# Attention behind a mixture of experts on one Trainium2 core: row maxima three head groups ahead of their exponentials

## The chip, the cores and the metric

The kernel runs on one core of a Trainium2 chip. The metric is device microseconds of one execution. Engines are named as in the profile: TensorE (PE, with its weight loads as PEld), VectorE (DVE), ScalarE (ACT), GpSimd (POOL) and SyncE (SP), which here only issues transfers.

## What is computed

For x of 4 batches with 512 positions of width 256, in float32:

```
xn = layernorm(x)
x  = x + attention(xn) + ffn(xn)        # ffn: 32 experts, top 6 of them, and a shared one

# attention: 16 heads of 16, rotary embedding on q and k, causal
scores = einsum('bhqd,bhkd->bhqk', q, k) / sqrt(16)
scores = where(causal, scores, -inf)
out    = softmax(scores) @ v            # per head, then @ Wo.T
```

## The kernel before

The program has four blocks in a row: routing, the dense products (q, k, v and the shared expert), a loop over 127 tiles of expert slots, and `attention_block`, which the change is in. It begins at about 519 us. It works on 16 groups of 4 heads, 4 groups for each batch (`G`, `GPB`, `NG`); group g belongs to batch g // 4. I call one turn of its main loop step g. Steps 16 to 18 only finish.

For a group the following is done.

- **Maxima.** `max_unit` computes scores with queries on the partitions in 11 units of up to 512 columns (L1134 and the causal mask L1136), and VectorE takes each row's maximum out of one of three banks (L1307). `turn_max` turns the 128 x 16 maxima on TensorE (L1185). `part1` negates them on ScalarE into `negm` (L1268), and `split_max` makes three bf16 parts of them on VectorE (L1313 to L1318). SyncE's `max_rows` stores `negm` to DRAM (L1059), waits for that (`m_out`) and reads it back into three rows of the q tile (L1062), which adds to the semaphore `m_in`. `negm` is a single buffer: `part1` waits until `m_out` tells that the rows of the group before have been stored.
- **Exponentials.** `exp_unit` computes scores again, with keys on the partitions and the three rows subtracting the maximum inside the matmul (L1155, with the mask L1157), in 10 units that alternate between two banks; ScalarE takes the exponentials (L1254, L1257). The first unit of a group waits for `m_in`.
- **Values.** One step later `pv` multiplies them with v and a column of ones (L1167), `turn_o` turns the result (L1177), and two steps later `normalise` divides it. Once for each batch, in the step with g % 4 = 1 and the next one (r = 1 and r = 2 in the code), its output is turned and projected with Wo (L1196, L1207).

In the same steps VectorE adds the experts' outputs to tile t = g of 128 tokens (`add_experts`, L1331). The six rows of each token are gathered by GpSimd (L1107), whose gathers for tile t start near the end of step t - 2, and the tile's starting value `base` is read by SyncE (L1054). Both are double buffered; the first addition of a tile waits for both.

The order on each engine is written by hand. `LEAD` says how many groups the maxima are ahead: in step g the units of group g + LEAD alternate with the exponentials of group g, and in the same step group g + LEAD - 1 is turned, negated and split at unit 3 to 4, so its store goes out in step g. Ahead of the loop come the maxima of LEAD groups. q and k are loaded one batch at a time into two buffers, in two halves of 12 transfers of 128 KB (`load_qk`, L1050). SyncE issues everything in one queue: the halves of batch 1 behind the row maxima of groups 0 and 1, the others behind those that are sent in steps 2, 4, 6 and 8. From step 14 on, where no maxima are left, the exponentials use five banks in place of two.

Of the kernel before, what the change touches and what calls it, by code (L numbers as in the profile page):

```python
# [21 lines left out]
KD = D // P  # L22
# [10 lines left out]
ROWS = len(QPART) * HD  # L33
HT_AT = 14
assert (E - HT_AT) * KD * M >= NT * HC * P and all((2 * t + 2 - HT_AT) * KD * M <= (t + 1) * HC * P for t in range(NT - 1))
G = 4
GPB = HEADS // G
# [82 lines left out]
def operand_loads(qk_parts, q, k, b, half):  # L120

    for i, (qpart, kpart) in enumerate(zip(QPART, KPART)):
        rows = slice(HD * i, HD * (i + 1))
        for dst, part, chunk in ((q, qpart, half), (k, kpart, KD + half)):
            yield (dst[rows, HEADS // KD * half:HEADS // KD * (half + 1)],
                   qk_parts[part, chunk, :, SEQ * b:SEQ * (b + 1)].rearrange("(h d) t -> d h t", d=HD))
# [7 lines left out]
def wait(eng, sem, n):  # L134

    if isinstance(n, int) and n <= 0:
        return
    eng.wait_ge(sem, n)


def ffn_attention_program(nc, A, out):
# [20 lines left out]
    with ExitStack() as whole:  # L162
# [13 lines left out]
        with ExitStack() as ffn:  # L176
# [14 lines left out]
            with ExitStack() as dense:  # L191
# [4 lines left out]
                dense_block(nc, shared)  # L196
            expert_block(nc, shared)
        attention_block(nc, shared)


# [765 lines left out]
def attention_block(nc, shared):  # L966
# [1 line left out]


    bank, ident, slot, topw = shared.bank, shared.ident, shared.slot, shared.topw  # L970
    LEAD = 2
    WIDE = [SEQ - P * j for j in range(TPB)]
    AT = [0, SEQ, 2 * SEQ, 2 * SEQ - WIDE[3]]
    PT_N = sum(WIDE)
    BUFS = 2
# [14 lines left out]
    A, out, max_dram = shared.A, shared.out, shared.max_dram  # L990

    with ExitStack() as ctx:
        def sb(name, shape, dt=F32):
            return ctx.enter_context(nc.sbuf_tensor(name, shape, dt))

        def sem(name):
            return ctx.enter_context(nc.semaphore(name))

        qs = [shared.q_first, sb("q_second", [ROWS + 3, HEADS, SEQ], BF16)]
# [22 lines left out]
        vpad_zero, vpad_ready = sem("vpad_zero"), sem("vpad_ready")  # L1022
        s_done, s_read = sem("s_done"), sem("s_read")
        m_turned, m_part1, m_rest, m_part2, m_part3, m_out = (sem(f"m_{s}") for s in ("turned", "part1", "rest", "part2", "part3", "out"))
        m_in = [sem(f"m_in{i}") for i in range(2)]
        st_done, exp_done = sem("st_done"), sem("exp_done")
        pv_done, oT_ready, o_turned, recip_ready, attn_ready = (sem(s) for s in ("pv_done", "oT_ready", "o_turned", "recip_ready", "attn_ready"))
        a_turned, aT_ready, wo_done, added = (sem(s) for s in ("a_turned", "aT_ready", "wo_done", "added"))
# [6 lines left out]
        def exp_bank(g, n):  # L1035


            m = n - NS * (NG - LEAD)
            if m < 0:
                return bST[n % 2], n - 1  # L1040
            return (bST + bS)[m % 5], n - 1 if m < 2 else n - 4 if m >= 5 else 0

        @block.sync
        def _(sp):
            def load_qk(b, half):
                if b >= BUFS:

                    sp.wait_ge(st_done, NS * (GPB * (b - BUFS) + GPB // 2 * (half + 1)))
                for dst, src in operand_loads(shared.qk_parts, qs[b % BUFS], ks[b % BUFS], b, half):
                    sp.dma_start(dst, src).then_inc(qk_in[b][half], 16)  # L1050

            def load_base(t):
                wait(sp, combined, t - 1)
                sp.dma_start(base[:, t % 2, :], shared.shared_y[t * P:(t + 1) * P, :]).then_inc(base_in[t % 2], 16)  # L1054

            def max_rows(g):

                sp.wait_ge(m_part3, g + 1)
                sp.dma_start(max_dram[g].rearrange("a h (c t) -> (h c) a t", t=P), negm[:]).then_inc(m_out, 16)  # L1059
                sp.wait_ge(m_out, 16 * (g + 1))  # L1060
                h0 = G * (g % GPB)
                sp.dma_start(qs[(g // GPB) % BUFS][ROWS:ROWS + 3, h0:h0 + G], max_dram[g]).then_inc(m_in[g % 2], 16)  # L1062

            def load_v(b):
                sp.dma_start(vraw[:, b], shared.v_dram[SEQ * b:SEQ * (b + 1), :].rearrange("(j p) n -> p j n", p=P)).then_inc(v_in[b], 16)


            load_base(0)
            load_base(1)
            load_v(0)  # L1070
            sp.wait_ge(ones_made, 1)
            sp.dma_start(ks[1][ROWS:ROWS + 3], ks[0][ROWS:ROWS + 3]).then_inc(ones_in, 16)
            for g in range(LEAD):
                max_rows(g)
                load_qk(1, g)
            sp.dma_start(w_o[:], A["woT"].rearrange("(p k) n -> p k n", k=KD)).then_inc(wo_in, 16)
            for k in range(2, NT):

                load_base(k)
                if k % GPB == 2 and k // GPB + 1 < BATCH:  # L1080
                    load_v(k // GPB + 1)
                if k - 2 + LEAD < NG:
                    max_rows(k - 2 + LEAD)

                if k % GPB == 3 and (k + 5) // GPB < BATCH:
                    load_qk((k + 5) // GPB, 0)
                if k % GPB == 1 and k > GPB and (k + 3) // GPB < BATCH:
                    load_qk((k + 3) // GPB, 1)
            sp.wait_ge(stored, 32 * BATCH)
# [31 lines left out]
        def _(pe):  # L1121
# [18 lines left out]
            def exp_unit(g, u):  # L1140

                b, n = g // GPB, NS * g + u
                if u == 0:
                    pe.wait_ge(m_in[g % 2], 16 * (g // 2 + 1))
                    if g == 0:
                        pe.wait_ge(ones_made, 1)
                    if g == GPB:
                        pe.wait_ge(ones_in, 16)
                bk, used = exp_bank(g, n)
                wait(pe, exp_done, used)  # L1150
                if g == NG - LEAD and 2 <= u < 5:
                    pe.wait_ge(s_read, NM * NG)
                for h, j, col in SUNITS[u]:
                    hh = G * (g % GPB) + h
                    pe.matmul(bk[:, col:col + WIDE[j]], ks[b % BUFS][:, hh, j * P:(j + 1) * P],  # L1155
                              qs[b % BUFS][:, hh, j * P:SEQ], start=True, stop=True)
                    mm = pe.matmul(bk[:, col:col + P], ident16[:], futureT16[:], start=False, stop=True, skip_group_check=True)  # L1157
                mm.then_inc(st_done, 1)
# [52 lines left out]

            for g in range(LEAD):
                for u in range(NM):
# [3 lines left out]
            for g in range(NG + 3):  # L1217
                b, r = g // GPB, g % GPB
                for u in range(NM):
                    if g + LEAD < NG:  # L1220
                        max_unit(g + LEAD, u)
                    if g < NG and u < NS:
                        exp_unit(g, u)
                    attn_step = b >= 1 and r == 1
                    if u < 2 and r == 2 and b >= 1:
                        project(b - 1, 2 + u)
                    if u == 3 and g - 1 + LEAD < NG:
                        turn_max(g - 1 + LEAD, 2 * b if r >= 2 else 2 * (b - 1))
                    if 4 <= u < 4 + TPB and 1 <= g <= NG:
                        pv(g - 1, u - 4)  # L1230
                    if attn_step and u in (5, 7):
                        turn_attn(b - 1, (u - 5) // 2, min(g + LEAD, NG))
                    if u == 10 and 1 <= g <= NG:
                        turn_o(g - 1)
                    if attn_step and u >= 9:
                        project(b - 1, u - 9)
# [169 lines left out]
```

## Time and profile before

| | us |
|---|---|
| median of 3 runs | 789.74 (789.0 to 790.58) |
| span of the profiled execution | 785.1 |
| TensorE busy | 675.5 (86%) |
| VectorE busy | 447.5 (57%) |
| ScalarE busy | 283.1 (36%) |
| GpSimd busy | 357.5 (46%) |

The span runs from the first to the last instruction of one execution; the runs' times hold in addition what lies around it, here 4.7 us. The busy shares are means over all four blocks. In attention the engines wait for each other at every step, so the views by time (waits, timeline, transfers) say more there than the totals.

### The profile page before, as it was taken

What the parts mean: (1) busy time and instruction counts of PE and PEld (TensorE: products, weight loads), DVE (VectorE), ACT (ScalarE), POOL (GpSimd) and SP (SyncE); (2) the same over time, 40 slices, a digit from 0 to 9 for tenths busy, and PEclk for the clock granted to TensorE, in tenths of its full rate; (3) what the DMA queues carried; (4) which work ended last, traced back from release to release, by engine and by line L of the source; (5) the groups of instructions that cost most, each with busy time, mean ns of one, the idle gap of its engine ahead of it and who ended that gap; (6) DMA issues with size and microseconds to landing.
All of it is one profiled execution on the core that took longest, in us unless ns stands there. A gap on an engine that the chain in (4) does not pass through costs nothing. (4 is left out here: it accounts for less than half of the span.)

```text
span 785.1 us, 15198 instructions
## 1 busy us (share of the span) xinstructions
PE 675.5 (86%) x3845; PEld 460.6 (59%) x3846; DVE 447.5 (57%) x1028; ACT 283.1 (36%) x611; POOL 357.5 (46%) x545
## 2 busy tenths in 40 slices
PE   4998887864999999999999999966686865879985
PEld 4743565542777777777777776733343533445553
DVE  5599677761444444444444444457576746649951
ACT  2333455554222222222222222213353423425652
POOL 1043699993444444444444434335333506233530
PEclk9999999995999999999999999977788988789999
DMA  6573588882555333333333323339956929572320
GB/s 228 166 153 83 186 240 254 253 253 81 148 156 155 116 100 107 102 105 105 102 103 104 106 94 96 97 108 145 168 84 124 149 70 178 65 163 65 96 77 27
DMA packets 87972, 102.37 MB, mean 130 GB/s; under 512 B 10895, under 2 KB 77423, under 8 KB 87935
## 3 DMA queue, kind: packets, MB, share of 16 engines
q1 hardware_dynamic: 75058, 70.60, 36.0%
q0 software_dynamic: 10704, 29.24, 14.8%
q10 hardware_dynamic: 2176, 2.10, 0.8%
q8 instruction: 18, 0.29, 0.2%
q14 instruction: 16, 0.13, 0.1%
HBM read 70.33 MB, written 31.52 MB: 130 GB/s over the span
## 5 line engine op out<-in xcount | busy, mean ns | idle before, releaser
L852 POOL DMA_INDIRECT xg<-xn_dram,token x127 | 123.6, 973 | 162.7 <-PE bank L867 159.9
L874 PE MATMUL bank<-w_gu,exT 128*128 x508 | 174.5, 467 | 0.0
L1307 DVE TENSOR_REDUCE mx<-bank 128x1 f32<-128x512 f32 (+3 forms) x176 | 108.7, 635 | 72.7 <-PE bank L1136 70.7
L890 PE MATMUL bank<-w_dn,ehT 88*128 x508 | 130.9, 379 | 1.1 <-ACT ehT L923 1.1
L948 DVE TENSOR_TENSOR eh<-bank,esilu 128x176 f32<-128x176 f32 x127 | 43.4, 342 | 142.4 <-ACT esilu L928 142.4
L1254 ACT ACTIVATE pt<-bank 128x512 f32<-128x512 f32 x128 | 76.3, 598 | 120.0 <-PE bank L1157 116.3
L890 PEld LDWEIGHTS bank<-w_dn,ehT 88*128 88x128 f32 x508 | 96.3, 190 | 34.8 <-issue 1.5
L1107 POOL DMA_INDIRECT gath<-slots_y_dram,cidx x96 | 91.7, 955 | 37.4 <-issue 24.4
L874 PEld LDWEIGHTS bank<-w_gu,exT 128*128 128x128 f32 x508 | 89.1, 196 | 27.4 <-issue 1.0
L928 ACT ACTIVATE esilu<-bank 128x176 f32<-128x176 f32 x127 | 40.3, 317 | 134.8 <-PE bank L874 134.8
L923 ACT ACTIVATE ehT<-bank 88x256 f32<-88x256 f32 x127 | 48.2, 379 | 102.4 <-PE bank L883 102.4
L632 POOL TENSOR_SCALAR front<-row,tile_of 128x128 f16<-128x128 f16 x96 | 68.8, 735 | 3.4 <-POOL tile_of L628 3.4
L953 DVE COPY ey<-bank 128x256 f32<-128x256 f32 x127 | 53.9, 425 | 28.5 <-PE bank L890 28.5
L943 DVE COPY exT<-bank 128x256 f32<-128x256 f32 x127 | 53.9, 424 | 20.4 <-PE bank L867 18.8
L867 PE MATMUL bank<-const,xg 128*128 128x128 f32 x254 | 53.4, 292 | 12.1 <-DMA xg<-xn_dram,token 12.0
L1155 PE MATMUL bank<-front 99*128 99x512 bf16 (+3 forms) x128 | 37.6, 332 | 29.6 <-DMA front<-max_dram 29.6
L1136 PE MATMUL bank<-future,ident 128*128 128x128 bf16 x256 | 54.4, 238 | 0.0
L1157 PE MATMUL bank<-futureT,ident 128*128 128x128 bf16 x256 | 51.2, 231 | 0.0
L1113 POOL COPY vpad<-vraw 128x256 f32<-128x256 f32 x16 | 6.3, 396 | 96.8 <-PE bank L1167 92.1
L867 PEld LDWEIGHTS bank<-const,xg 128*128 128x128 f32 x254 | 40.7, 205 | 14.4 <-DMA xg<-xn_dram,token 13.5
L883 PE MATMUL bank<-const,eh 128*88 128x128 f32 x254 | 48.9, 273 | 0.0
L1167 PE MATMUL bank<-pt,vpad 128*32 128x128 f32 (+3 forms) x512 | 47.3, 446 | 0.0
(149 smaller groups left out, 1007.2 us busy)
## 6 DMA issues: line engine op xcount, KB each, us to landing
slots_y_dram<-ey SPq DMA_DIRECT2D x127, 128.0 KB, 1.7
qk_parts_dram<-front SPq DMA_DIRECT2D x24, 256.0 KB, 2.7
front<-qk_parts_dram SPq DMA_DIRECT2D x48, 128.0 KB, 3.6
w_dn<-in_down_w_dram SPq DMA_DIRECT2D x4, 1408.0 KB
w_gu<-in_gate_w_dram SPq DMA_DIRECT2D x16, 352.0 KB, 3.9
w_gu<-in_up_w_dram SPq DMA_DIRECT2D x16, 352.0 KB, 4.3
q_second<-qk_parts_dram SPq DMA_DIRECT2D x24, 128.0 KB, 7.4
k_second<-qk_parts_dram SPq DMA_DIRECT2D x24, 128.0 KB, 8.1
```

The lines of the kernel that those rows point to most:

```text
L632: ins = pool.tensor_scalar(in_tile[:, b, j, :], row16[:], tile_of[:, b, j:j + 1], None, ALU.is_equal)
L852: pool.indirect_dma_start(out=xg[:, b, :], out_offset=None, in_=shared.xn_dram, in_offset=bass.IndirectOffsetOnAxis(ap=token[:, b:b + 1], ...
L867: mm = pe.transpose(psX[b][:, k * P:(k + 1) * P], xg[:, b, k::KD], ident)
L874: mm = pe.matmul(psGU[b][:, 0:2 * M].rearrange("p (g m) -> p g m", g=2), xT[:, b, k, :], w_gu[:, :, bass.ds(e, 1), k, :].rearrange("p g e ...
L890: mm = pe.matmul(psY[b][:, 0:D], hT[:, b, k, :], w_dn[:, bass.ds(e, 1), k, :].rearrange("p e n -> p (e n)"), start=(k == 0), stop=(k == 1))
L943: dve.tensor_copy(xT[:, b].rearrange("p k t -> p (k t)"), psX[b][:, 0:D]).then_inc(xT_ready, 1)
L953: dve.tensor_copy(y[:, b, :], psY[b][:, 0:D]).then_inc(y_copied, 1)
L1107: pool.indirect_dma_start(out=gath[:, b, j, :], out_offset=None, in_=shared.slots_y, in_offset=bass.IndirectOffsetOnAxis(ap=idx[:, b, j:j ...
L1136: mm = pe.matmul(bk[:, i * w + c * P:(i + 1) * w], ident16[:], future16[:], start=False, stop=True, skip_group_check=True)
L1157: mm = pe.matmul(bk[:, col:col + P], ident16[:], futureT16[:], start=False, stop=True, skip_group_check=True)
L1254: nc.scalar.activation(pt[:, g % 2, h, AT[j]:AT[j] + SEQ], bk[:], ACT.Exp, scale=float(SCALE)).then_inc(exp_done, 1)
L1307: dve.tensor_reduce(mx[:, g % 2, h0:h0 + len(heads), c], bS[n % 3][:, 0:w * len(heads)].rearrange("p (h k) -> p h k", k=w), AX.X, ALU.max) ...
```

## The change

`LEAD` becomes 3. Ahead of the loop three groups of maxima are computed, two of them turned, negated and split; in step g the maxima are those of group g + 3, and group g + 2 is negated, split and stored. The read-back of the rows counts on LEAD + 1 = 4 semaphores in turn, since more than two can now be open. `load_qk(1, g)` keeps its two calls. Steps 13, 14 and 15 have no maxima, and the five banks are used from step 13 on.

```diff
-    LEAD = 2
+    LEAD = 3
...
-        m_in = [sem(f"m_in{i}") for i in range(2)]
+        m_in = [sem(f"m_in{i}") for i in range(LEAD + 1)]
...
-                sp.dma_start(qs[(g // GPB) % BUFS][ROWS:ROWS + 3, h0:h0 + G], max_dram[g]).then_inc(m_in[g % 2], 16)
+                sp.dma_start(qs[(g // GPB) % BUFS][ROWS:ROWS + 3, h0:h0 + G], max_dram[g]).then_inc(m_in[g % (LEAD + 1)], 16)
...
             for g in range(LEAD):
                 max_rows(g)
-                load_qk(1, g)
+                if g < KD:
+                    load_qk(1, g)
...
-                    pe.wait_ge(m_in[g % 2], 16 * (g // 2 + 1))
+                    pe.wait_ge(m_in[g % (LEAD + 1)], 16 * (g // (LEAD + 1) + 1))
```

ScalarE at the start of attention: L1268 (L1269 after the change) is `part1`, `pt` takes the exponentials of a group's ten units. Before:

```order
L1268 ACTIVATE negm<-bank 16x128 [waits m_turned]
L1254 ACT_TABLE_LOAD
L1254 ACTIVATE pt<-bank 128x512 [waits st_done] x2
L1257 ACTIVATE pt<-bank 128x2x256 [waits st_done]
L1254 ACTIVATE pt<-bank 128x512 [waits st_done]
L1268 ACTIVATE negm<-bank 16x128 [waits m_out,m_turned]
L1254 ACTIVATE pt<-bank 128x512 [waits st_done] x3
```

And with the change:

```order
L1269 ACTIVATE negm<-bank 16x128 [waits m_turned]
L1269 ACTIVATE negm<-bank 16x128 [waits m_out,m_turned]
L1255 ACT_TABLE_LOAD
L1255 ACTIVATE pt<-bank 128x512 [waits st_done] x2
L1258 ACTIVATE pt<-bank 128x2x256 [waits st_done]
L1255 ACTIVATE pt<-bank 128x512 [waits st_done]
L1269 ACTIVATE negm<-bank 16x128 [waits m_out,m_turned]
L1255 ACTIVATE pt<-bank 128x512 [waits st_done] x3
```

Group 1 is negated ahead of the first exponential, and the negation behind the fourth exponential of step 0 is that of group 2, which waits for the store of group 1.

VectorE in the same place: `mx` are the maxima, `mrest` and `negm` the split, `acc<-gath,topw,base` is the first addition of an experts' tile. Before:

```order
L1307 TENSOR_REDUCE mx<-bank 128x4 [waits s_done]
L1313 SCALAR_TENSOR_TENSOR mrest<-bank,negm 16x128 [waits m_part1]
L1316 CAST negm<-mrest 16x128 [waits m_rest]
L1318 TENSOR_TENSOR negm<-mrest,negm 16x128 [waits m_part2]
L1307 TENSOR_REDUCE mx<-bank 128x1 [waits s_done] x8
L1307 TENSOR_REDUCE mx<-bank 128x2 [waits s_done] x2
L1307 TENSOR_REDUCE mx<-bank 128x4 [waits s_done]
L1307 TENSOR_REDUCE mx<-bank 128x1 [waits m_turned,s_done]
L1307 TENSOR_REDUCE mx<-bank 128x1 [waits s_done]
L1331 SCALAR_TENSOR_TENSOR acc<-gath,topw,base 128x256 [waits gathered0,base_in0]
```

And with the change, from the split of group 1 on:

```order
L1314 SCALAR_TENSOR_TENSOR mrest<-bank,negm 16x128 [waits m_part1]
L1317 CAST negm<-mrest 16x128 [waits m_rest]
L1319 TENSOR_TENSOR negm<-mrest,negm 16x128 [waits m_part2]
L1308 TENSOR_REDUCE mx<-bank 128x1 [waits m_turned,s_done]
L1308 TENSOR_REDUCE mx<-bank 128x1 [waits s_done] x7
L1308 TENSOR_REDUCE mx<-bank 128x2 [waits s_done] x2
L1308 TENSOR_REDUCE mx<-bank 128x4 [waits s_done]
L1308 TENSOR_REDUCE mx<-bank 128x1 [waits m_turned,s_done]
L1308 TENSOR_REDUCE mx<-bank 128x1 [waits s_done]
L1332 SCALAR_TENSOR_TENSOR acc<-gath,topw,base 128x256 [waits gathered0,base_in0]
```

A split and eleven reductions more stand ahead of the first addition.

SyncE's queue behind the second half of batch 1's loads (L1050), up to the first loads of batch 2; `max_dram<-negm` is a group's store and the row below it the read-back:

```order
 L1050 DMA q_second<-qk_parts_dram 16x8x512
 L1050 DMA k_second<-qk_parts_dram 16x8x512
-L1076 DMA w_o<-in_woT_dram 128x512
-L1054 DMA base<-shared_y_dram 128x256
-L1065 DMA vraw<-v_dram 128x4x256
-L1059 DMA max_dram<-negm 16x3x128
-L1062 DMA front<-max_dram 3x2048
-L1054 DMA base<-shared_y_dram 128x256
-L1059 DMA max_dram<-negm 16x3x128
-L1062 DMA front<-max_dram 3x2048
+L1059 DMA max_dram<-negm 16x3x128
+L1062 DMA front<-max_dram 3x2048
```

The store and read of group 2 have moved ahead of w_o, base and v, directly behind the loads; from there on each store is that of one group later at the same place between the loads.

## Rows read from the trace of the kernel before

**Rows 1.** The page's head, and the TensorE clock granted in 40 slices, in tenths.

```profile
span 785.1 us, 15198 instructions
...
PEclk9999999995999999999999999977788988789999
```

**Rows 2.** Waits from 535 to 786 us: who waits for whom, total, times, longest.

```profile
PE bank L1155 <- DMA front<-max_dram: 29.6, 4, 10.4
...
PE bank L1155 <- DMA q_second<-max_dram: 13.2, 2, 7.3
```

**Rows 3.** TensorE's timeline: start, us, engine, line, operation, [idle before it, releaser].

```profile
535.38 0.39 PE L1155 MATMUL bank<-front 99*128 99x512 bf16 x1
...
552.34 0.61 PE L1155 MATMUL bank<-front 99*128 99x512 bf16 x1 [7.94 <-DMA front<-max_dram]
...
571.19 0.61 PE L1155 MATMUL bank<-front 99*128 99x512 bf16 x1 [6.81 <-DMA front<-max_dram]
...
583.85 0.38 PE L1155 MATMUL bank<-front 99*128 99x512 bf16 x1
...
600.16 0.61 PE L1155 MATMUL bank<-q_second,k_second 99*128 99x512 bf16 x1 [5.94 <-DMA q_second<-max_dram]
...
633.52 0.60 PE L1155 MATMUL bank<-q_second,k_second 99*128 99x512 bf16 x1 [7.30 <-DMA q_second<-max_dram]
...
669.51 0.61 PE L1155 MATMUL bank<-front 99*128 99x512 bf16 x1 [10.41 <-DMA front<-max_dram]
...
682.44 0.38 PE L1155 MATMUL bank<-front 99*128 99x512 bf16 x1
...
701.02 0.61 PE L1155 MATMUL bank<-front 99*128 99x512 bf16 x1 [4.42 <-DMA front<-max_dram]
...
726.81 0.38 PE L1155 MATMUL bank<-q_second,k_second 99*128 99x512 bf16 x1
...
737.02 0.38 PE L1155 MATMUL bank<-q_second,k_second 99*128 99x512 bf16 x1
...
750.74 0.38 PE L1155 MATMUL bank<-q_second,k_second 99*128 99x512 bf16 x1
...
761.60 0.38 PE L1155 MATMUL bank<-q_second,k_second 99*128 99x512 bf16 x1
...
768.86 0.66 PE L1177 MATMUL bank<-const,oT 128*128 128x128 f32 x4 [0.83 <-ACT oT L1263]
```

**Rows 4.** VectorE's timeline in the prologue: the last reduction of groups 0 and 1.

```profile
526.54 0.69 DVE L1307 TENSOR_REDUCE mx<-bank 128x4 f32<-128x512 f32 x1 [0.16 <-PE bank L1136]
...
535.10 1.29 DVE L1307 TENSOR_REDUCE mx<-bank 128x4 f32<-128x512 f32 x2 [0.16 <-PE bank L1136]
```

**Rows 5.** SyncE's timeline in steps 2 and 3: start, issue time, line.

```profile
577.73 0.30 SPq L1059 DMA_DIRECT2D max_dram<-negm  x1
...
579.42 5.54 SPq L1050 DMA_DIRECT2D front<-qk_parts_dram  x12
...
589.98 0.31 SPq L1059 DMA_DIRECT2D max_dram<-negm  x1
...
598.31 0.26 SPq L1062 DMA_DIRECT2D q_second<-max_dram  x1
```

**Rows 6.** SyncE's timeline in steps 4 and 5.

```profile
608.20 5.53 SPq L1050 DMA_DIRECT2D front<-qk_parts_dram  x12
...
631.80 0.27 SPq L1062 DMA_DIRECT2D q_second<-max_dram  x1
```

**Rows 7.** DMA issues from 610.8 to 618.3 us: count, KB each, median us to landing.

```profile
vraw<-v_dram SPq DMA_DIRECT2D x1, 512.0 KB, 17.4
...
gath<-slots_y_dram,cidx POOLq DMA_INDIRECT x6, 11.9
```

**Rows 8.** Timeline of VectorE and ScalarE in step 12.

```profile
728.84 0.47 DVE L1331 SCALAR_TENSOR_TENSOR acc<-gath,topw,base 128x256 f32<-128x256 f32 x1
...
729.56 0.25 ACT L1268 ACTIVATE negm<-bank 16x128 bf16<-16x128 f32 x1
```

## The prediction, made before the changed kernel ran

> **What bounds the kernel now.** I read the page first: a span of 785.1 us, and a TensorE clock that is full through the experts' loop and drops to 0.7 and 0.8 in the slices after it, where attention begins [rows 1]. So attention, from about 519 us on, is where TensorE stops. The view of waits says for what: the first matmul of a step's exponentials (L1155) waits for the row maxima that come back from DRAM, four times for rows of `front` and twice for rows of `q_second`, 29.6 + 13.2 = 42.8 us in all [rows 2]. The timeline of TensorE gives the six places and the starts of steps 0, 1, 2, 3, 4, 6, 8, 9, 10, 12, 13, 14 and 15, and as its last row the end of step 15's matmuls [rows 3]: the waits stand ahead of steps 1, 2, 4, 6, 8 and 10 (7.94, 6.81, 5.94, 7.30, 10.41 and 4.42 us), and the L1155 that ends one takes 0.61 us where an undisturbed one takes 0.38: the clock is at 1.2 instead of 2.4 GHz there.
>
> Undisturbed, a step takes 737.02 - 726.81 = 10.21 us [rows 3]. After a wait it takes longer: step 1 took 552.34 to 564.38 (571.19 less its wait), 12.04 us; step 2 12.66; step 8 12.93. These are 1.8, 2.5 and 2.7 over 10.21. With their mean of 2.3 for all six, the slow clock costs 14 us beside the 42.8. A step with the projection of a batch (r = 1) is 701.02 - 4.42 - 682.44 = 14.2 with maxima. Steps without maxima: step 14 10.86, step 15 761.60 to 768.86, 7.26; so one group of maxima is worth 10.21 - 7.26 = 2.95 us inside a step.
>
> Why are the maxima late? In step 2 the store of the rows is issued at 577.73, and SyncE goes on at once; then it issues the 12 q and k loads of batch 2, first at 579.42. The next store, issued at 589.98, is answered only at 598.31, 18.9 us after the first of those loads, and the rows reach TensorE 1.85 us later [rows 3, 5]. The store stands behind the loads. With v's load behind them it is 631.80 - 608.20 = 23.6 us [rows 6], and a gather of Pool issued meanwhile lands after 11.9 us in the median [rows 7]. I call this length S, from the first load of a set to the answer of what stands behind it. There are six such sets: A and B ahead of and in step 0, C to F in steps 2, 4, 6 and 8. Every one of the six waits is behind one set.
>
> **The change, part by part.**
>
> The prologue gets a third group of maxima before the first exponential. VectorE's last reduction of group 0 starts at 526.54 and that of group 1 at 535.10 [rows 4]: a group with its split costs 8.56 us, and nothing else runs there. **+8.6.** In return step 13 computes no maxima: **-2.9** [rows 3]. The tail from step 14 on has the same work as before.
>
> The wait at L1155 goes everywhere: the rows of group g are now stored in step g - 2, and a store at about 6 us of a step has 4 + 10.2 us until they are read, plus whatever else is late. **-42.8** and **-14** of slow clock. But two other waits then come last, and both hang on the same sets of loads.
>
> First, `negm` has one buffer. ScalarE's negation of group g + 2 (`part1`, in step g between exponentials) waits for `m_out` of group g + 1, stored one step before. Ahead of the change that store had already been read back when the step began. ScalarE reaches `part1` 2.75 us into a step [rows 3, 8]: 729.56 - 726.81. Queued behind it are the step's other exponentials, hence TensorE's two banks, and VectorE's split.
>
> Second, VectorE adds the experts' outputs of tile t at 728.84 - 726.81 = 2.0 us of step t [rows 3, 8], and for this needs the gathers and the `base` tile t. Base t stands directly behind the 12 loads on SyncE's queue, and the gathers run beside them. In the kernel before, the L1155 wait comes ahead of both and covers them. No row prints base's landing; it is bounded by the loads ahead of it and v behind it, which landed 17.4 us after its issue [rows 7]. (The Trainium skill, DMA: Bandwidth & Descriptors, Queues, rings and completion order, says that descriptors of one ring are consumed in order, though their writes may finish out of order. By this base follows the loads; no row here shows it.) I take gathers and base as done at S = 19.2, between the two measured ends, nearer to 18.9 as only one set has v right behind it in the stretch that matters; set D gets 21.
>
> Now the walk. A full step is 10.2, one with r = 1 14.1, and one with r = 2 from batch 1 on about 13 (between 10.21 and step 14's 10.86 + 2.95). A set's first load goes out about 7.8 us into its step (579.42 is 8.2 into a step that began at the slow clock [rows 3, 5]).
> - Step 0: group 1's rows reach TensorE at 552.34 in the kernel before, so their store was answered at 550.5. Step 0 starts at 535.4 + 8.6 = 544.0, `part1` is due at 546.8 and waits 3.7; some of this is slack of ScalarE. Cost 2.7.
> - Step 1: starts at 544.0 + 9.1 + 2.7 = 555.8 (9.1 is step 0 up to its wait: 544.4 - 535.4). Group 2's store now stands behind set B, which still goes out right after group 1's read, about 550.8, so it is answered at 550.8 + 18.9 = 569.7; `part1` is due at 558.5 plus slack. Cost 9.5 to 10.5, I take 9.5. This is the step that eats the lead first.
> - Step 4, after set C: ready at 7.8 + 19.2 = 27.0 after step 2's start, needed at 20.4 + 2.0 = 22.4. Cost 4.6.
> - Step 6, after set D: 7.9 + 21.1 = 29.0 against 10.2 + 14.1 + 2.0 = 26.3. Cost 2.7.
> - Step 8, after set E, issued some 10.5 into step 6: 29.7 against 13 + 10.2 + 2.0 = 25.2. Cost 4.6.
> - Step 10, after set F: 7.8 + 19.1 = 26.9 against 26.3. Cost 0.6.
>
> The sum is **+24.7** of waits, and with shorter stops I put the slow clock at **+5** (1.8 after step 1 and about 1 after three others). Odd steps find the DMA queues drained.
>
> Total: 785.1 + 8.6 - 2.9 - 42.8 - 14 + 24.7 + 5 = 763.7 us of span. The median of the runs stands 4.7 us above the profiled span, so **768.4 us**, 2.7% faster. At the point where step 3 begins the new kernel should still be about 4 us behind the old one (587.5 against 583.85); it gains only after that.
>
> **Rivals.**
>
> *The loads end early.* In step 1, 4, 6, 8 and 10 each us off S is a us off the wait while there is one. At S = 16 the waits are 2.7 + 6.5 + 1.4 + 0.9 = 11.5 and the slow clock 3: 748.5, or 753 us measured. For it: gathers beside the loads may be fewer at the time; against: 18.9 is what the set with the least beside it gave [rows 5].
>
> *Everything is hidden.* 785.1 + 8.6 - 2.9 - 42.8 - 14 = 734, or 739 us. It needs S under 9 in step 1 and is against every row.
>
> *Slower: the sets grow.* Steps that are shorter put the same gathers, base tiles and loads into less time. If each set takes D's 23.6 [rows 6], the waits are 2.7 + 14 + 9 + 5.3 + 8.6 + 5.1 = 44.7, as much as before, the slow clock costs 10, and the prologue's 8.6 - 2.9 is lost on top: 788.7, or 793.4 us. From S of about 23 on the change loses. For it speaks set D; against, that D had 512 KB of v directly behind it, which the store of step 5 had to wait for, and that the gathers and base needed next stand ahead of v. By the Trainium skill (the same page, Issuing engines are not separate DMA queues) transfers of Pool and SyncE share the same engines and interleave, which is this rival's ground; [rows 7] agree with it.
>
> *No effect.* The edit could also only move the wait from TensorE's L1155 to ScalarE's `part1` one for one. That is S of about 22.5 and gives 788 to 791.
>
> **How the numbers follow.** Forecast, 760 to 777: 0.55. Early loads, 750 to 760: 0.22. Everything hidden: 0.03. Between 777 and 788: 0.08. Within 0.2% of 789.7, about what a measurement can tell from no change: 0.04. Slower: 0.08. The range 753 to 783 leaves some 2 in 10 out, more of it above. Faster 0.88, same 0.04, slower 0.08.
>
> **What would show it.** In the changed kernel's profile the waits of L1155 for `max_dram` are gone. Instead ScalarE's `part1` (L1269) waits for `max_dram<-negm` in steps 0 and 1, for some 10 us in step 1, and VectorE's first add of experts (L1332, base form) waits for a DMA in steps 4, 6 and 8, 3 to 5 us each. The first exponential starts near 544, step 3 near 587 and step 13 near 719. Wrong would be: L1155 still waiting; step 1 going through at once (then B isn't what the store stands behind); or no wait at L1332 but one at `part1` in the even steps (then the gathers and base come earlier than the store, some 3 us less in all).

## The result, and the profile after

The changed kernel takes 763.27 us (median of 4 runs, 761.58 to 765.21) against 789.37 for the kernel before; the ratio is 0.9689 with a 95% interval of 0.9651 to 0.9727. The forecast was 768.4, so the result is 5.1 below it, and the range 753 to 783 holds it.

The page's head, with the TensorE clock and the DMA share in 40 slices, answers to [rows 1]:

```profile
span 760.9 us, 15197 instructions
...
PEclk9999899995899999999999999996779999999997
...
DMA  7575488984355433333333332433995897793320
```

The span went from 785.1 to 760.9 us, 24.2 less. The clock's dip is shorter than before, and the last slice has a 7 that the kernel before had not. Behind the experts' loop the DMA engines are busy over half of the time until the last set has landed.

The view of waits from 535 us on, answering to [rows 2] (who waits for whom, total, times, longest):

```profile
ACT negm L1269 <- DMA max_dram<-negm: 20.2, 4, 9.3
...
PE bank L1156 <- ACT pt L1255: 10.6, 2, 7.4
...
DVE acc L1332 <- DMA base<-shared_y_dram: 8.7, 2, 4.7
...
PE bank L1135 <- DVE mx L1308: 8.5, 3, 4.1
```

No L1156 waits for `max_dram` any more, where 42.8 us stood. ScalarE's `part1` waits for the store, and VectorE's first addition for `base`. TensorE in turn waits for them: its exponentials for ScalarE (3.20 and 7.36 us, in steps 0 and 1), and its maxima (L1135) for VectorE's reductions, which stand behind the addition (4.10 and 3.27 us, in steps 4 and 8).

TensorE's timeline, the starts of steps 0 to 9 and 12 to 14, and the end of step 15's matmuls as in [rows 3]:

```profile
543.90 0.63 PE L1156 MATMUL bank<-front 99*128 99x512 bf16 x1
...
556.14 0.38 PE L1156 MATMUL bank<-front 99*128 99x512 bf16 x1
...
575.54 0.38 PE L1156 MATMUL bank<-front 99*128 99x512 bf16 x1
...
585.75 0.38 PE L1156 MATMUL bank<-front 99*128 99x512 bf16 x1
...
595.95 0.38 PE L1156 MATMUL bank<-q_second,k_second 99*128 99x512 bf16 x1
...
611.77 0.38 PE L1156 MATMUL bank<-q_second,k_second 99*128 99x512 bf16 x1
...
625.83 0.38 PE L1156 MATMUL bank<-q_second,k_second 99*128 99x512 bf16 x1
...
639.46 0.38 PE L1156 MATMUL bank<-q_second,k_second 99*128 99x512 bf16 x1
...
649.67 0.38 PE L1156 MATMUL bank<-front 99*128 99x512 bf16 x1
...
664.70 0.38 PE L1156 MATMUL bank<-front 99*128 99x512 bf16 x1
...
702.54 0.38 PE L1156 MATMUL bank<-q_second,k_second 99*128 99x512 bf16 x1
...
712.46 0.38 PE L1156 MATMUL bank<-q_second,k_second 99*128 99x512 bf16 x1
...
723.25 0.38 PE L1156 MATMUL bank<-q_second,k_second 99*128 99x512 bf16 x1
...
740.88 0.66 PE L1178 MATMUL bank<-const,oT 128*128 128x128 f32 x4 [0.83 <-ACT oT L1264]
```

A step runs here from its first L1155 (L1156) to that of the next one, so a wait ahead of a step counts to the step before it. Undisturbed, step 0 takes 9.0 us, an ordinary step 10.2, one with r = 1 14.1 and one with r = 2 13.6.

| step | took before | takes now | over an undisturbed step, now |
|---|---|---|---|
| 0 | 16.96 | 12.24 | 3.2 |
| 1 | 18.85 | 19.40 | 9.2 |
| 2 and 3 | 28.97 | 20.41 | 0 |
| 4 and 5 | 33.36 | 29.88 | 5.6 |
| 6 and 7 | 35.99 | 23.84 | 0 |
| 8 | 12.93 | 15.03 | 4.8 |
| 13 | 13.72 | 10.79 | 0 |

Step 1 is longer than before, as forecast: the walk had step 3 at 587.5, and it starts at 585.75, still 1.9 behind the kernel before. From step 4 on the new kernel leads. What stops it is seen on ScalarE in steps 0, 1 and 4 (timeline, `part1` alone):

```profile
550.80 0.27 ACT L1269 ACTIVATE negm<-bank 16x128 bf16<-16x128 f32 x1 [3.16 <-DMA max_dram<-negm]
...
568.31 0.27 ACT L1269 ACTIVATE negm<-bank 16x128 bf16<-16x128 f32 x1 [9.30 <-DMA max_dram<-negm]
...
603.07 0.27 ACT L1269 ACTIVATE negm<-bank 16x128 bf16<-16x128 f32 x1 [4.26 <-DMA max_dram<-negm]
```

on VectorE in steps 4, 6 and 8 (the first addition of the tile):

```profile
602.80 0.48 DVE L1332 SCALAR_TENSOR_TENSOR acc<-gath,topw,base 128x256 f32<-128x256 f32 x1 [4.74 <-DMA base<-shared_y_dram]
...
628.61 0.48 DVE L1332 SCALAR_TENSOR_TENSOR acc<-gath,topw,base 128x256 f32<-128x256 f32 x1
...
655.69 0.48 DVE L1332 SCALAR_TENSOR_TENSOR acc<-gath,topw,base 128x256 f32<-128x256 f32 x1 [3.91 <-DMA base<-shared_y_dram]
```

and on SyncE around set C:

```profile
584.10 5.61 SPq L1050 DMA_DIRECT2D front<-qk_parts_dram  x12
...
591.88 0.31 SPq L1059 DMA_DIRECT2D max_dram<-negm  x1
...
603.00 0.26 SPq L1062 DMA_DIRECT2D q_second<-max_dram  x1
```

The store issued at 591.88 is answered 18.9 us after the first load of the set, the same 18.9 as in [rows 5]; VectorE gets its base tile at the same time. So two engines are held in step 4, ScalarE until 603.07 and VectorE until 602.80, and in step 8 again: `part1` waits 3.46 us there, until 655.98, and the addition until 655.69. The four waits of `part1` are the 20.2 us of the view above. These rows don't tell which of the two costs the step its time; e1 and e2 bear on that. In step 6 neither waits for a transfer.

One change is not in attention's loop. TensorE's last projections, kernel before and then after:

```profile
776.91 1.99 PE L1207 MATMUL bank<-w_o,aT 128*128 128x256 f32 x8 [0.69 <-ACT aT L1273]
...
779.78 1.96 PE L1207 MATMUL bank<-w_o,aT 128*128 128x256 f32 x8 [0.88 <-DVE acc L1354]
```

```profile
749.32 3.78 PE L1208 MATMUL bank<-w_o,aT 128*128 128x256 f32 x8 [0.69 <-ACT aT L1274]
...
753.98 3.63 PE L1208 MATMUL bank<-w_o,aT 128*128 128x256 f32 x8 [0.88 <-DVE acc L1355]
```

The same matmuls take 1.99 and 1.96 us in one and 3.78 and 3.63 in the other: over the last 12.8 us the granted clock is 0.98 before and 0.63 after. From the end of step 15's matmuls to the end of the span it is 16.2 us before and 20.0 after, 3.8 us given away with no change of work. The lead doesn't decide this. The same stretch takes 16.2 us in e4 and e10 too, 17.5 to 17.9 in e1, e2, e3, e5, e6, e9 and e11, and 19.8 to 20.2 in e7, e8 and e12 (one profiled execution each): short and long ones with a lead of two (16.2 in e4, 20.0 in e8) as with a lead of three (16.2 in e10, 20.0 in the changed kernel).

### The profile page after: what moved, and what is told of

Its sections match the earlier page's. It is cut to its first block and busy times, and to the rows that moved or that the text cites. A ratio compares the mean times of both kernels' runs of the same rounds, so it can differ in the third digit from the quotient of the medians.

```text
span 760.9 us, 15197 instructions
## 1 busy us (share of the span) xinstructions
PE 675.3 (89%) x3844; PEld 459.8 (60%) x3846; DVE 446.7 (59%) x1028; ACT 282.8 (37%) x611; POOL 359.8 (47%) x545
## 5 line engine op out<-in xcount | busy, mean ns | idle before, releaser
L943 DVE COPY exT<-bank 128x256 f32<-128x256 f32 x127 | 53.9, 425 | 20.5 <-PE bank L867 19.1
L867 PEld LDWEIGHTS bank<-const,xg 128*128 128x128 f32 x254 | 40.7, 206 | 14.4 <-DMA xg<-xn_dram,token 13.6
L1158 PE MATMUL bank<-futureT,ident 128*128 128x128 bf16 x256 | 49.4, 225 | 0.0
L1135 PE MATMUL bank<-front 96*128 96x512 bf16 (+3 forms) x128 | 41.4, 368 | 8.8 <-DVE mx L1308 5.1
L1168 PE MATMUL bank<-pt,vpad 128*32 128x128 f32 (+3 forms) x512 | 49.0, 460 | 0.0
L883 PEld LDWEIGHTS bank<-const,eh 128*88 128x88 f32 x254 | 40.4, 159 | 10.8 <-issue 0.2
```

The costliest lines, as they stand in the source:

```text
L867: mm = pe.transpose(psX[b][:, k * P:(k + 1) * P], xg[:, b, k::KD], ident)
L883: mm = pe.transpose(psH[b][0:MH, k * P:(k + 1) * P], h[:, b, k::2], ident)
L1135: pe.matmul(bk[:, i * w:(i + 1) * w], qs[b % BUFS][0:ROWS, hh, c * P:(c + 1) * P], ks[b % BUFS][0:ROWS, hh, 0:w], start=True, stop=True)
L1168: mm = pe.matmul(bO[32 * h:32 * h + 32, j * P:SEQ], vpad[:, g % 2, j, h, :], pt[:, g % 2, h, AT[j]:AT[j] + WIDE[j]], start=(j == 0), stop= ...
```

## The experiments

Line numbers in a kernel with an edit ahead of them are shifted by a few. The kernel before was timed again beside each (787.6 to 788.6 us).

### e1: two buffers for `negm`

```diff
-    negm = sb("negm", [G * TPB, 3, P], BF16)
+    negm = sb("negm", [G * TPB, 2, 3, P], BF16)
...
-    wait(act, m_out, 16 * g)
+    wait(act, m_out, 16 * (g - 1))
```

> The changed kernel with two buffers for negm, so that part1 waits for the store of two groups before. My theory (what is left in steps 0 and 1 is the store of one group behind a set of loads, and negm's one buffer turns it into a wait of ScalarE): part1's waits of 3.2 and 9.3 us in steps 0 and 1 go, step 1 starts near 553, but the rows of group 2 still arrive only near 570, so L1156 waits there again for some 6 us and step 2 starts near 571 to 572 instead of 575.5. Steps 4 and 8 keep 15 to 16 us, since base holds them. 3 to 5 us less than the changed kernel: 758 to 760. Rival (the single buffer alone costs these waits): both go whole, 12 us less, 751.

760.5 us, ratio 0.9643 (0.9597 to 0.9689). Both waits of `part1` are gone; L1156 waits 7.90 us for group 2's rows ahead of step 2, and step 2 takes 12.1 us at the slow clock. The rows are late themselves, the single buffer only stops ScalarE a little earlier. `part1` waits for no store in steps 4 and 8 either, but VectorE still waits there for `base`, 3.06 and 4.87 us, and the two steps take 12.7 and 16.05 us. So the late `base` is enough to hold a step. The gain of 2.8 us on the changed kernel is just short of the 3 to 5 expected, and the two intervals overlap.

### e2: `base` ahead of the loads

```diff
-                load_base(k)
+                if not (k > 3 and (k - 1) in (3, 5, 7, 9)):
+                    load_base(k)
...
+                if k in (3, 5, 7, 9):
+                    load_base(k + 1)
                 if k % GPB == 3 and (k + 5) // GPB < BATCH:
                     load_qk((k + 5) // GPB, 0)
```

> The changed kernel with the base tile of the next step issued ahead of each of the sets of loads C to F, not behind it. My theory (base, gathers and store all finish with the set, at 19 to 20 us): the wait of L1332 in steps 4 and 8 stays as one for gathers, or moves to part1, and shrinks by 0 to 2 us each: 760 to 763. Rival (only base is late, since only it stands in SyncE's queue behind the loads, and gathers take turns with them): steps 4 and 8 lose their waits down to part1's own, 2 to 3 us each, and together about 4 to 9 us go: 754 to 759.

761.35 us, ratio 0.9662 (0.9631 to 0.9693), within the theory's range. The waits of the addition in steps 4 and 8 stay, at 5.1 and 5.6 us, now under other names:

```profile
DVE acc L1335 <- issue: 5.6, 1, 5.6
...
DVE acc L1335 <- DMA gath<-slots_y_dram,cidx: 5.1, 1, 5.1
```

Issued ahead of the loads, `base` lands in 2.3 and 2.8 us, and so it had been late by its place behind them. But that was not what counted: in step 4 the gathers come at the same late time, and `part1` again waits for the store, 4.98 and 5.09 us in steps 4 and 8. For step 8 the view names no releaser, so that it is the gathers there too is not shown.

### e3 and e7: without the sets C to F

```diff
-                if k % GPB == 3 and (k + 5) // GPB < BATCH:
-                    load_qk((k + 5) // GPB, 0)
-                if k % GPB == 1 and k > GPB and (k + 3) // GPB < BATCH:
-                    load_qk((k + 3) // GPB, 1)
...
-                if u == 0 and g % 2 == 0:
+                if u == 0 and g % 2 == 0 and b < BUFS:
```

> The kernel before (lead of two) without the four sets of loads C to F for batches 2 and 3; their scores are computed from batches 0 and 1. My theory (each late store stands behind a set): the waits ahead of steps 4, 6, 8 and 10 go, 28.1 us, with 8 us of slow clock, the two in steps 1 and 2 stay: 753. Rival (the gathers alone make stores late, or the chain from maxima to rows is too long for a lead of two): at least 3 us stay ahead of most steps, 765 to 785.

> The changed kernel without the sets C to F (batches 2 and 3 are computed from the tiles of batches 0 and 1). Theory (what is left in steps 4 and 8 is these sets alone): 5.6 and 4.8 us less than the changed kernel: 751 to 754, and within 3 us of e3, the kernel before without them, since there the lead gains only in steps 1 and 2, some 7 us, and pays 5 us net for the prologue. Rival (gathers are late by themselves now that steps are shorter): waits of L1332 stay, over 757.

Both kernels leave out half of the q and k loads, so batches 2 and 3 are computed from the tiles of batches 0 and 1; only their times are read here. 753.26 us for the lead of two, ratio 0.9563 (0.9533 to 0.9593), and 751.61 for the lead of three, 0.9546 (0.9516 to 0.9575). Both are as the theory had them. With the lead of two, all that is left of TensorE's waits for rows is that of steps 1 and 2:

```profile
PE bank L1151 <- DMA front<-max_dram: 15.2, 2, 8.0
```

Steps 4 to 12 run at 10.2, 14.1 and 13.6 us in both. Away from the sets a lead of two is enough, and a third group is worth nothing that these runs can tell, with A and B still there. Nearly all of the 26 us that it gains are at the sets C to F.

### e4: the loads in another queue, lead of two

```diff
-                if k % GPB == 3 and (k + 5) // GPB < BATCH:
-                    load_qk((k + 5) // GPB, 0)
-                if k % GPB == 1 and k > GPB and (k + 3) // GPB < BATCH:
-                    load_qk((k + 3) // GPB, 1)
...
+                for dst, src in pairs[2 * u:2 * u + 2]:
+                    act.dma_start(dst, src).then_inc(qk_in[b][half], 16)
...
                         exp_unit(g, u)
+                        load_some(g, u)
```

> The kernel before (lead of two) with the sets C to F issued by ScalarE, two transfers behind each of the exponentials 0 to 5 of the same step, so that they stand in another queue than the stores. Theory of the queue (a store is late because it is in one queue with the loads): stores of steps 3, 5, 7, 9 are answered in 2 to 5 us, the four waits go but for 1 to 2 us each, ScalarE's issuing costs 0 to 1 us a set: 753 to 762. Rival (the 16 DMA engines are full, whatever the queue): stores still take 8 to 13 us and the time stays at 785 to 792.

794.15 us, ratio 1.0078 (1.0055 to 1.0101): far from the theory's time, and 2 us above the rival's. ScalarE's first two loads of set C, and SyncE's stores of groups 3 and 5 with the reads behind them:

```profile
573.93 0.89 ACTq L1266 DMA_DIRECT2D front<-qk_parts_dram  x2
```

```profile
579.71 0.30 SPq L1059 DMA_DIRECT2D max_dram<-negm  x1
...
587.84 0.25 SPq L1062 DMA_DIRECT2D front<-max_dram  x1
...
609.71 0.30 SPq L1059 DMA_DIRECT2D max_dram<-negm  x1
...
621.66 0.25 SPq L1062 DMA_DIRECT2D q_second<-max_dram  x1
```

SyncE's queue holds no q or k loads here. Yet the first store is answered after 8.1 us, the second after 12.0. Over those two stretches the view by windows has all 16 DMA engines busy (a share of 1.18 and 1.10, where 1 is all of them). My theory of the queue fell: a store is as late without the loads ahead of it in its queue, while the engines are busy with them. The set starts at 573.93 instead of near 579, so it now delays the store of its own step instead of the next: L1155's counterpart waits 3.84, 9.79, 4.52 and 10.45 us ahead of steps 3, 5, 7 and 9, 28.6 us in all where the waits ahead of steps 4, 6, 8 and 10 had been 28.1.

### e5 and e6: the loads as early as their tiles allow

```diff
             load_v(0)
+            load_qk(1, 0)
...
-                if g < KD:
-                    load_qk(1, g)
+                if g == 1:
+                    load_qk(1, 1)
...
+                if k % GPB == 3 and (k + 5) // GPB < BATCH:
+                    load_qk((k + 5) // GPB, 0)
+                if k % GPB == 1 and k > GPB and (k + 3) // GPB < BATCH:
+                    load_qk((k + 3) // GPB, 1)
                 if k - 2 + LEAD < NG:
                     max_rows(k - 2 + LEAD)
-                if k % GPB == 3 and (k + 5) // GPB < BATCH:
-                    load_qk((k + 5) // GPB, 0)
-                if k % GPB == 1 and k > GPB and (k + 3) // GPB < BATCH:
-                    load_qk((k + 3) // GPB, 1)
```

This is e5, on top of e1's buffers. In e6, with the lead of two and one buffer, set B goes out behind the rows of group 0.

> The changed kernel with two buffers for negm and each set of loads issued as soon as its tile is free: A at the start of attention, B right behind the rows of group 1, C to F ahead of the step's store, when the steps that read the tile have ended (some 8 us earlier than in the changed kernel). After e4 my theory is that a set fills the DMA engines for 17 to 20 us, in whatever queue, and that what counts is whether this stretch ends before base, gathers and rows are due. Then the waits of steps 0, 1, 4 and 8 go but for 1 or 2 us: 739 to 746. Rival (the engines hold more than fits in two steps, so a set's end moves with its start only in part): waits of 3 to 5 us stay in steps 4 to 10: 750 to 758.

> The kernel before (lead of two) with the loads issued early as in e5. Theory: with a lead of two the rows of group 3 are stored some 6 us after set C begins and are due at step 3; the store is answered 17 to 19 us after C's start, so waits of about 9 to 11 us stand ahead of steps 3, 5, 7 and 9 in place of those ahead of 4, 6, 8 and 10: 785 to 800. Rival (early loads help by themselves, the lead is not needed): 750 to 770.

With the lead of three (and two `negm`) 755.12 us, ratio 0.9581 (0.9531 to 0.9632): 8 us better than the changed kernel, but 9 short of the theory, and the rival's figure. Steps 0 to 2 now take 9.7, 10.2 and 10.2 us. The rest came back at odd steps, as waits for the gathers of tiles 3, 5 and 9:

```profile
DVE acc L1333 <- DMA gath<-slots_y_dram,cidx: 11.3, 3, 5.9
...
PE bank L1157 <- DMA front<-max_dram: 2.6, 1, 2.6
```

With the lead of two 797.27 us, ratio 1.0101 (1.0058 to 1.0144), inside its expectation. The waits of sets C to F are where the theory puts them, ahead of odd steps (three of four, that ahead of step 7 is 4.29):

```profile
597.94 0.61 PE L1157 MATMUL bank<-front 99*128 99x512 bf16 x1 [9.28 <-DMA front<-max_dram]
...
630.17 0.61 PE L1157 MATMUL bank<-q_second,k_second 99*128 99x512 bf16 x1 [9.81 <-DMA q_second<-max_dram]
...
697.24 0.61 PE L1157 MATMUL bank<-front 99*128 99x512 bf16 x1 [9.52 <-DMA front<-max_dram]
```

Set A, now issued at the start, costs as well: the first exponential waits 11.90 us, and step 1 7.37, where the kernel before waited 7.94 and 6.81 ahead of steps 1 and 2. In these two kernels the early loads are worth something only with the longer lead.

### e8: without the gathers, lead of two

```diff
                 for j in range(TOPK):
-                    pool.indirect_dma_start(out=gath[:, b, j, :], out_offset=None, in_=shared.slots_y,
+                    if t < 2:
+                        pool.indirect_dma_start(out=gath[:, b, j, :], out_offset=None, in_=shared.slots_y,
```

> The kernel before without GpSimd's gathers for tiles 2 to 15 (the additions use what the buffers hold). It splits the 18.9 us of a set into loads and the six to eight gathers beside them. My estimate: a gather takes 0.7 us of the set, so stores are answered 4 to 6 us earlier and the waits ahead of steps 4, 6, 8 and 10 fall from 28 to 8 to 12 us: 765 to 772. Rival (the 12 loads alone set the length, as their writes go to 16 partitions each): 780 to 788.

The additions use what their buffers hold, so the output is not that of the layer. 772.9 us, ratio 0.9803 (0.9760 to 0.9847), a microsecond above the estimate. First load of set C, and the read that follows the store's answer:

```profile
579.82 5.53 SPq L1050 DMA_DIRECT2D front<-qk_parts_dram  x12
...
597.46 0.26 SPq L1062 DMA_DIRECT2D q_second<-max_dram  x1
```

S is 17.6 us where it was 18.9, and for set D 18.9 instead of 23.6. The four waits fall from 28.1 to 13.6, where 8 to 12 were expected. S is not all engine time, though. From 582 to 594 us all engines are busy (a share of 1.17) at 114 GB/s, from 595 to 596 their share is 0.24 and from 596 to 597 0.01, while the answer of the store comes at 597.46. So the 12 loads of 128 KB with a base tile behind them hold the engines for some 14 to 15 us, and about 2 us more pass until the store is answered. In the kernel before the engines are still busy then (0.98 from 596 to 597 us, at 323 GB/s): the gathers fill the end of the stretch. They move the answer of the store by 1.3 us at set C and 4.7 at D.

### e9 and e10: the start of a set in between

```diff
-    sp.wait_ge(st_done, NS * (GPB * (b - BUFS) + GPB // 2 * (half + 1)))
+    sp.wait_ge(st_done, NS * (GPB * (b - BUFS) + GPB // 2 * (half + 1)) + 4)
```

This is e9, on top of e5; e10 has 7 in place of 4.

> e5 with the sets C to F held until the fourth unit of the step's exponentials is through, some 3 us later than in e5 and 5 us earlier than in the changed kernel. e5 moved the waits from steps 4 and 8 to steps 3, 5 and 9 (gathers of the odd tiles). Theory: the 17 to 20 us of a set fit between the two due times, gathers of the odd tile at 2 us of step g + 1 and base and gathers of the even tile at 2 us of step g + 2, only from a start near 3 to 5 us of step g; the waits are 0 to 2 us at each: 745 to 751. Rival (the engines carry too much in any case): 753 to 758.

> As e9, but held until the seventh unit, some 6 us into the step. Theory: the odd steps have no wait and the even steps 4 and 8 have most of the changed kernel's, 3 us each: 749 to 755, between e9 and the changed kernel with its first steps mended as in e5. Rival (the start of a set doesn't matter between these points): as e9 within 1 us.

756.17 us (ratio 0.9576, 0.9492 to 0.9661) and 763.64 (0.9677, 0.9603 to 0.9751). e9 lies where its rival had it, and e10 above both of its theories: steps 3 and 4 of e9 lose 6.8 us and step 9 6.5. I had overlooked that the held wait stands on SyncE ahead of the step's store, so the rows themselves are now asked for after the set and land with it. In e10 TensorE waits for them as in the kernel before:

```profile
596.01 0.61 PE L1157 MATMUL bank<-q_second,k_second 99*128 99x512 bf16 x1 [6.86 <-DMA q_second<-max_dram]
...
654.80 0.61 PE L1157 MATMUL bank<-front 99*128 99x512 bf16 x1 [6.89 <-DMA front<-max_dram]
```

The two don't measure the start of a set alone, and I don't read them so. That a better start of a set exists, as e9's theory had it, stays open with these two.

### e11: a lead of four

```diff
-    LEAD = 3
+    LEAD = 4
```

> The changed kernel with a lead of four. Theory (after a lead of three nothing waits for the rows themselves, and the prologue pays 8.5 us a group, 2.9 of it given back at the end): 5.6 us more, and 2 to 8 us more since the maxima of groups 8 and 10 now need a set of loads at the start of steps 4 and 6: 770 to 778. Rival (each further group of lead goes on hiding waits): 750 to 760.

775.05 us, ratio 0.9826 (0.9760 to 0.9892). The time is as expected, its parts are not. The first exponential starts 13.7 us later than in the changed kernel, not 8.5, since `part1` of group 2 now waits 13.27 us in the prologue for the store of group 1, which is under way beside set A. And the maxima that wait for the q and k tiles are those of groups 8 and 12, not 8 and 10:

```profile
610.63 0.61 PE L1135 MATMUL bank<-front 96*128 96x512 bf16 x1 [8.26 <-DMA front<-qk_parts_dram]
...
666.80 0.61 PE L1135 MATMUL bank<-k_second,q_second 96*128 96x512 bf16 x1 [5.68 <-DMA k_second<-qk_parts_dram]
```

### e12: each set where its window is widest

e5 with D and F back behind the store:

```diff
                 if k % GPB == 3 and (k + 5) // GPB < BATCH:
                     load_qk((k + 5) // GPB, 0)
-                if k % GPB == 1 and k > GPB and (k + 3) // GPB < BATCH:
-                    load_qk((k + 3) // GPB, 1)
                 if k - 2 + LEAD < NG:
                     max_rows(k - 2 + LEAD)
+                if k % GPB == 1 and k > GPB and (k + 3) // GPB < BATCH:
+                    load_qk((k + 3) // GPB, 1)
```

> e5 with sets D and F put back behind the store of their step, where the changed kernel has them, while A, B, C and E stay early. In the changed kernel only C and E made a wait at their due time (steps 4 and 8; step 5 or 9, 14 us long, lies between D or F and their due time), and in e5 only C, D and F did (steps 3, 5 and 9; E had the 13.6 us of step 6). Theory (each set costs what sticks out of the stretch between the due times around it, independently): waits of 2.6 at step 0 and 3.9 at step 3, none after D, E and F: some 9 us less than e5, 744 to 749. Rival (the sets are coupled, one that moves pushes the next): 751 to 758.

749.46 us, ratio 0.9515 (0.9482 to 0.9549): faster than both kernels, 14 us below the changed one. What is left are the waits of steps 0, 3 and 4:

```profile
PE bank L1157 <- DMA q_second<-max_dram: 2.6, 1, 2.6
...
PE bank L1157 <- DMA front<-max_dram: 2.5, 2, 2.2
...
DVE acc L1333 <- DMA gath<-slots_y_dram,cidx: 1.8, 1, 1.8
```

After D, E and F no more than 0.26 us is waited, ahead of step 8. The median is half a microsecond above the theory's band, and its profiled execution has the slow clock in the tail too (20.2 us against 17.5 in e5's). Between theory and rival the time alone does not decide (749.46 lies between 749 and 751); the rows do, as the waits are those of the theory.

## Why the prediction was right, and where its steps missed

- **Prologue and end.** +8.6 and -2.9 were forecast; the first exponential starts 8.5 later, and step 13 takes 2.9 less. Both held; 0.5 of the 8.5 had arisen ahead of the third group, as the last reduction of group 0 starts at 527.02 and not at 526.54.
- **The waits of L1155.** They are gone, 42.8 us. Their slow clock, put at 14 us from three steps, was about 12: steps 6 and 10 without a wait take 13.63 us, not the 13 that I took, so those two had lost only 1.6 and 2.0.
- **Step 1.** 9.5 us plus the clock were forecast at `part1`, and it waited 9.30; step 0 3.16 against 2.7. Together with the starts (544.0, 555.8, 577.3 forecast; 543.90, 556.14, 575.54 measured) this part of the walk held within 2 us. e1 shows that the buffer was rightly seen as the place of the wait, not its source. Set B ended early, 17.2 us after its first load (551.03 to 568.24) where 18.9 were taken, and the step lost 9.2 us in all, where 9.5 and 1.8 of slow clock had been put: step 3 starts 1.75 us ahead of the forecast 587.5.
- **Steps 4 and 8.** 4.6 of wait each and a microsecond of clock were forecast. VectorE waited 4.74 and 3.91, TensorE behind it 4.10 and 3.27, the granted clock was 0.60 from 604 to 608 us and 0.57 from 658 to 662, and the steps lost 5.6 and 4.8. The prediction named the addition alone; `part1` waited as well, 4.26 and 3.46.
- **Steps 6 and 10.** Missed: 2.7 and 0.6 were forecast, nothing was lost. The term that was mis-sized is S = 21 for set D. The addition of step 6 starts at 628.61, 20.0 us after the set's first load at 608.60, and does not wait, so base and gathers were there within 20.0. It also starts 2.8 us into such a step and not 2.0, and the set went out 3.2 us ahead of step 5 and not 2.3. The margin is thin: in e1 the addition of step 6 starts 20.5 us after the set's first load (606.72 to 627.20) and waits 1.58 for `base`. So the miss is one of size.
- **The cause.** "The store stands behind the loads" was wrong as a mechanism: e4 shows a store late by 8.1 and 12.0 us in a queue without them. Base's place in the queue did make `base` late, but not the addition: with `base` ahead of the loads (e2) it waits as long. In their place: a set and what goes beside it keep the DMA engines busy for 17 us and more (some 15 in e8, without the gathers), and a store or a gather asked for meanwhile comes back near the end of that. In the changed kernel the two give the same walk, since each late store is both issued behind a set and answered at its end; that is why the number was good all the same, and in this it was lucky. Where the sets were moved the difference told: in e4 by the stores, in e5 by the gathers of tiles 3, 5 and 9, which stand in no queue with them.
- **The tail, and the sum.** Not foreseen: 3.8 us of slow clock in the last projections, which the other runs show to come and go. Without it the span would be 757.1, 6.6 below the forecast of 763.7. The waits and the clock after the change were overrated by 6.9 (29.7 forecast, 22.8 measured), the slow clock of the kernel before by 1.8 the other way, and some 1.5 are small gains in steps that had no term (step 12 0.3, step 14 0.5, the rest under 0.2 each). Step 13 was forecast near 719 and starts at 712.46. That the profiled span of 760.9 lies so near to 763.7 is in part this tail, by chance.

Of the rivals, "the sets grow" and "no effect" are out: S stayed at 18.9 for set C, and went from 21.1 to 20.4 for E. "Everything is hidden" did not come, and even e12 does not reach its 739. "The loads end early" is out for sets C and E; B ended 1.7 us early. The prediction's sum for this rival puts 0.9 at set E where its own terms give 1.3, which changes nothing in its place.

Open is why 128 KB of q or k take over a microsecond of all engines (some 14.5 us for 12 loads in e8). Each load writes 16 partitions in pieces of 1 KB; I tried no other layout. Open too is what decides the clock of the tail from one execution to the next.

## What to carry to other kernels

When a pipelined result is waited for, look first at what the DMA engines do between its store and its read: here four of the six waits went when four sets of loads were left out (e3), the lead of two being enough without them, and the other two shrank to one of 2.6 us when A and B were issued earlier with the longer lead (e5). A longer lead is a way over such a stretch, and it only works up to the next thing that the same stretch delays; one step further (e11) it costs. With the lead in place it paid to move each set of loads to where the next due time is farthest away: that, with a second buffer for `negm`, gave another 14 us (e12).

## What was not expected of the hardware

A 12 KB store took 8.1 and 12.0 us (e4) beside a set of loads in another queue, and 1.4 us once a set had landed (606.91 to 608.30 in the changed kernel). The Trainium skill (DMA: Bandwidth & Descriptors, Queues, rings and completion order) says that each engine takes turns between the queues it has work for, one packet at a time. By that I would have had the store back sooner; e4 measured 8.1 and 12.0, and the measurement decides. What the turns look like inside an engine, no row here shows.

The granted clock in the tail fell to 1.2 GHz in the changed kernel (a mean of 0.63 over the last 12.8 us), where TensorE did the same short bursts between the same waits of 0.7 to 0.9 us as in the kernel before, which kept 2.4 (0.98). Over 14 profiled executions with the same work there the stretch took 16.2, 17.5 to 17.9, or 19.8 to 20.2 us.
